# Per-chunk loading of attention operands, position rows scaled once, and a different use of PSUM banks in a two-layer network on one core

## The edit

- The position rows of the operands were made head by head (four heads on ScalarE, twelve on GpSimd). Now the rows of eight heads at a time are made in four ScalarE operations on 96 partitions during layer 0, kept in DRAM, and loaded by DMA with the rest of an operand. Inputs `slopes`, `pos_rows` and `pick` are laid out for 96 partitions.
- The operands of the first pair of heads are loaded chunk by chunk, each behind the stores of that chunk. The scratch tiles of the split (QV, QR, QP) move out of OPS.
- The ranks of the experts are made by five VectorE operations for each chunk. Sorting has 29 steps, two at each tile, from tile 0.
- The order of the chunks in a pair is 0, 1, 2, 3 (it was 0, 3, 1, 2).
- From tile 44 on, pass A uses banks 0, 1 and 6 (it was 0 and 1), and both halves of an expert block's first products use bank 5 (they were in 5 and 6), the second half nine steps behind the first (it was four). The steps at which the blocks stand move.
- The expert bias work is put at steps 17 to 39, in `BIAS_AT`, on TensorE and ScalarE.

```diff
+ROWS8 = POS * H // 2
+
+ORDER = (0, 1, 2, 3)
...
-TURN_AT = {chunk_end(m) - 1 + (3, 4, 5, 3)[m % NC]: m for m in range(NC * PAIRS)}
-HEADS_AT = {chunk_end(m) - 1 + LEAD + (15, 11, 11, 11)[m % NC]: m for m in range(NC * PAIRS)}
+TURN_AT = {chunk_end(m) - 1 + 5: m for m in range(NC * PAIRS)}
+HEADS_AT = {chunk_end(m) - 1 + LEAD + 11: m for m in range(NC * PAIRS)}
...
-DOWN_AT = {n + 14: b for n, b in BLOCK_AT.items()}
-FETCH_AT = {n - 18: b for n, b in BLOCK_AT.items()}
+DOWN_AT = {n + 22: b for n, b in BLOCK_AT.items()}
+FETCH_AT = {n - 16: b for n, b in BLOCK_AT.items()}
...
-        QV = ops32[:, 0:2048].rearrange("p (m n) -> p m n", m=4)
-        QR = ops32[:, 2048:4096].rearrange("p (m n) -> p m n", m=4)
-        QP = ops32[:, 4096:7168].bitcast(BF16).rearrange("p (m j n) -> p m j n", m=4, j=3)
+        QV = pr32[:, 0:2048].rearrange("p (m n) -> p m n", m=4)
+        QP = [part.bitcast(BF16).rearrange("p (m j n) -> p m j n", m=2, j=3)[:, m] for part in
+              (w2flat[:, 2 * WQG:2 * WQG + 1536], TG[:, :, :, :].rearrange("p a b n -> p (a b n)")[:, 0:1536])
+              for m in range(2)]
+        RIVAL = u32[:, 512:768].rearrange("p (t e f) -> p t e f", t=TC, e=E)
+        EQUAL = u32[:, 768:1024].rearrange("p (t e f) -> p t e f", t=TC, e=E)
+        PROWS = [w2flat[0:ROWS8, 2 * WQG + 1024 * n:2 * WQG + 1024 * n + 1024].bitcast(BF16) for n in range(2)]
...
+            for n in range(4):
+                sp.wait_ge(rows_made, n + 1)
+                sp.dma_start(all_rows[n // 2, :, n % 2, :], PROWS[n % 2]).then_inc(rows_kept[n % 2], 16)
...
-            with sp.Fori(0, NC) as c:
-                for m in range(4):
-                    side, half = m // 2, m % 2
-                    sp.wait_ge(qk_p2, 4 * c + m + 1)
-                    sp.dma_start(parts[side, :, half * P:half * P + P, ds(c * CH, CH)].rearrange("j f t -> f j t"),
-                                 QP[:, m, :, :]).then_inc(parts_out[m], 16)
...
+                sp.dma_start(OPS[0:POS, h % 4, :, :], all_rows[h // 8, POS * (h % 8):POS * (h % 8) + POS, :, :]).then_inc(
+                    opa_in[h // 2 % 2], 16)
...
-            for m in range(4):
-                sp.wait_ge(parts_out[m], 16 * NC)
-            load(0)
-            load(1)
+            sp.wait_ge(rows_kept[0], 32)
+            sp.wait_ge(rows_kept[1], 32)
+            for c in range(NC):
+                cols = slice(CH * c, CH * c + CH)
+                for m in range(4):
+                    side, half = m // 2, m % 2
+                    sp.wait_ge(qk_p2, 4 * c + m + 1)
+                    sp.dma_start(parts[side, :, half * P:half * P + P, cols].rearrange("j f t -> f j t"),
+                                 QP[m]).then_inc(parts_out[m], 16)
+                sp.wait_ge(parts_out[0], 16 * c + 16)
+                sp.wait_ge(parts_out[2], 16 * c + 16)
+                for h in range(2):
+                    sp.dma_start(OPS[0:POS, h, :, cols], all_rows[0, POS * h:POS * h + POS, :, cols]).then_inc(first_in[c], 16)
+                    for side in range(2):
+                        row = POS
+                        for first, parts_of, times_of in LOADS[side]:
+                            rows = HD * parts_of * times_of
+                            src = parts[side, first:first + parts_of, HD * h:HD * h + HD, cols]
+                            if times_of > 1:
+                                src = src.broadcast_to([times_of, HD, CH])
+                            sp.dma_start(OPS[row:row + rows, h, side, cols], src).then_inc(first_in[c], 16)
+                            row += rows
...
+            for m in range(4):
+                sp.wait_ge(parts_out[m], 16 * NC)
             load(2)
             load(3)
...
-                    rows(2 * p + 2)
-                    rows(2 * p + 3)
...
+            act.wait_ge(scl, 6)
+            act.wait_ge(cast_in, 32)
+            for n in range(4):
+                if n >= 2:
+                    act.wait_ge(rows_kept[n % 2], 16)
+                act.activation(PROWS[n % 2], POSR[:, n % 2, :], ACT.Copy, scale=SCL[:, n % 2, n // 2:n // 2 + 1])\
+                    .then_inc(rows_made, 1)
...
-            first_of(0)
-            first_of(1)
...
-                act.activation(TH[:, b % 2, half], PS[5 + f][:, 0:SLOTS], ACT.Tanh, scale=0.851 / WS,
+                act.activation(TH[:, b % 2, half], PS[5][:, 0:SLOTS], ACT.Tanh, scale=0.851 / WS,
...
+            def rank(c):
+
+                tiles = slice(TC * c, TC * c + TC)
+                own = LG[:, tiles, :].unsqueeze(3).broadcast_to([P, TC, E, E])
+                other = LG[:, tiles, :].unsqueeze(2).broadcast_to([P, TC, E, E])
+                lower = TAB[:, E * NT + 32:].rearrange("p (e f) -> p e f", e=E).unsqueeze(1).broadcast_to([P, TC, E, E])
+                dve.wait_ge(lg_copied, TC * c + TC)
+                if c == 0:
+                    dve.wait_ge(table_in, 16)
+                else:
+                    dve.wait_ge(ranked, 5 * c)
+                dve.tensor_tensor(RIVAL, other, own, ALU.is_gt).then_inc(ranked, 1)
+                dve.tensor_tensor(EQUAL, other, own, ALU.is_equal).then_inc(ranked, 1)
+                dve.wait_ge(ranked, 5 * c + 2)
+                dve.tensor_tensor(EQUAL, EQUAL, lower, ALU.mult).then_inc(ranked, 1)
+                dve.wait_ge(ranked, 5 * c + 3)
+                dve.tensor_tensor(RIVAL, RIVAL, EQUAL, ALU.add).then_inc(ranked, 1)
+                dve.wait_ge(ranked, 5 * c + 4)
+                dve.tensor_reduce(RANK[:, tiles, :], RIVAL, AX.X, ALU.add).then_inc(ranked, 1)
...
+                if c:
+                    rank(c - 1)
+            rank(NC - 1)
...
-            for e in range(E):
-                rival = LG[:, :, e:e + 1].broadcast_to([P, NT, E])
-                if e:
-                    step(dve.tensor_tensor(TMP[:, :, 0:e], rival[:, :, 0:e], LG[:, :, 0:e], ALU.is_gt))
-                if e < E - 1:
-                    step(dve.tensor_tensor(TMP[:, :, e + 1:E], rival[:, :, e + 1:E], LG[:, :, e + 1:E], ALU.is_ge))
-                if e:
-                    step(dve.tensor_tensor(RANK[:, :, 0:e], RANK[:, :, 0:e], TMP[:, :, 0:e], ALU.add))
-                if e < E - 1:
-                    step(dve.tensor_tensor(RANK[:, :, e + 1:E], RANK[:, :, e + 1:E], TMP[:, :, e + 1:E], ALU.add))
...
-                if 3 <= n < 18:
-                    slots(n - 3)
+                for k in (2 * n, 2 * n + 1):
+                    if k < SORTED:
+                        sort(k)
...
-                bank = PS[tile % 4] if tile < WIDE else PS[tile % 2]
+                bank = PS[tile % 4] if tile < WIDE else PS[(0, 1, 6)[tile % 3]]
...
-                last = mm(PS[5 + f][:, SLOTS * part:SLOTS * part + SLOTS], W1B[b % 2][:, wp, col:col + P],
+                last = mm(PS[5][:, SLOTS * part:SLOTS * part + SLOTS], W1B[b % 2][:, wp, col:col + P],
...
+                if p == 0 and tile == OFF[c]:
+                    pe.wait_ge(first_in[c], 16 * 14)
                 if tile % PER_PAIR == 0:
-                    pe.wait_ge(opa_in[p % 2], 16 * 12 * (p // 2 + 1))
-                    if p >= 2:
-                        pe.wait_ge(opa_rows, 4 * p - 4)
-                    else:
-                        pe.wait_ge(first_rows, 4 * p + 4)
+                    wait(pe, opa_in[p % 2], 16 * 14 * ((p + 1) // 2))
                 if tile < WIDE:
                     wait(pe, a_reduced, tile - 3)
                 else:
-                    pe.wait_ge(a_reduced, tile - 1)
-                bank = PS[tile % 4] if tile < WIDE else PS[tile % 2]
+                    pe.wait_ge(a_reduced, tile - 2)
+                if tile == WIDE:
+                    pe.wait_ge(sorting, SORTED)
+                bank = PS[tile % 4] if tile < WIDE else PS[(0, 1, 6)[tile % 3]]
...
```

More of the change, by code:

```diff
@@ L90 @@
 END_PAIRS = [2 * c + r for c in ORDER for r in range(2)]
+MARKED, GAP, PLACED, EXPERTS_KNOWN, WEIGHED, SORTED = 1, 6, 19, 22, 28, 29
 END_AT = {650: 0, 655: 1, 661: 2, 665: 3, 675: 4, 679: 5}
-ADD_AT = {FIRST_BLOCK + EVERY * BLOCKS + 28 + 3 * n: t
+ADD_AT = {FIRST_BLOCK + EVERY * BLOCKS + 24 + 3 * n: t
           for n, t in enumerate([2 * q + r for q in END_PAIRS for r in range(2)])}
 GATHERS = 6
+BIAS_AT = {17 + 2 * k: k for k in range(NC + NT // 2)}
 BANK7 = sorted([(n, 0, m) for n, m in TURN_AT.items()] + [(n, 1, m) for n, m in HEADS_AT.items()]
@@ L276, in build @@
             sem("y_ready"), sem("ye_ps"), sem("ye_copied"), sem("carry"), sem("ot_ps"))
-        hot, count_ps, chain, slots_done, xr_high, xr_low = (
-            sem("hot"), sem("count_ps"), sem("chain"), sem("slots_done"), sem("xr_high"), sem("xr_low"))
+        count_ps, sorting, xr_high, xr_low = (
+            sem("count_ps"), sem("sorting"), sem("xr_high"), sem("xr_low"))
+        rows_made, ranked = sem("rows_made"), sem("ranked")
+        rows_kept = [sem("rows_kept0"), sem("rows_kept1")]
+        first_in = [sem(f"first_in{c}") for c in range(NC)]
         half_added = sem("half_added")
@@ L396, in fetch_block @@
```

(107 more changed lines are left out.)

198 lines of the change are left out of this document (93 added, 105 removed).

## The program it belongs to

```python
xn = layernorm(x)
s = linear_attention(xn)                      # layer 0, 16 heads of 16
x = x + s * silu(ternary_ffn(xn))
xn = layernorm(x)
# layer 1, attention: 16 heads of 16, causal, ALiBi bias
scores = einsum('bqhd,bkhd->bhqk', q, k) / sqrt(16)
scores = where(causal, scores + slopes[:, None, None] * (pos_k - pos_q), -1e9)
s = (softmax(scores) @ v) @ out_w.T + out_b
# layer 1, experts: 8 of them, the top 2 for each token
logits = xn @ gate_w.T + gate_b
top_vals, top_idx = top_k(logits, 2); routing = softmax(top_vals)
for e in range(8):
    h = xn @ w1[e].T + b1[e]
    y = h[:, 0::2] * sigmoid(1.702 * h[:, 0::2]) * (h[:, 1::2] + 1)
    out += (y @ w2[e].T + b2[e]) * sum(routing * (top_idx == e))
x = x + s * silu(out)
```

## Where the time went without the edit

| | |
|---|---|
| time, median of 3 | 993.84 us (988.03 to 995.57) |
| profiled execution, its own time | 991.38 us |
| its span | 989.6 us, mean granted clock 0.909 |
| TensorE (PE) busy | 810.1 us, 82% |
| VectorE (DVE) busy | 636.4 us, 64% |
| ScalarE (ACT) busy | 499.2 us, 50% |
| GpSimd (POOL) busy | 314.4 us, 32% |

### Its profile

One profiled execution on the slowest core, in us unless ns is written; L12 is line 12 of the kernel. 1 busy time (PEld: TensorE's weight loads), 2 busy tenths in 40 slices (PEclk: granted clock), 3 DMA queues, 4 the chain that ended last, 5 costly groups with the idle time before them and its releaser, 6 DMA issues.

```text
span 989.6 us, 13782 instructions
## 1 busy us (share of the span) xinstructions
PE 810.1 (82%) x4909; PEld 390.3 (39%) x4910; DVE 636.4 (64%) x1197; ACT 499.2 (50%) x1030; POOL 314.4 (32%) x363
## 2 busy tenths in 40 slices
PE   4584579906779989998999999999999895888996
PEld 2243254504214444444544444444444431223443
DVE  5999997566646666666566667566666664863121
ACT  2342317852546555655565655565665562546241
POOL 2766873141740060042006006002400615420111
PEclk9797879957779999999999999999999997979695
DMA  9401302332222234315223522521452112112000
GB/s 324 161 0 65 106 22 85 128 119 77 105 96 55 54 90 94 97 55 109 63 64 101 104 65 68 104 76 44 120 96 54 57 46 75 49 33 86 22 33 32
DMA packets 72393, 80.03 MB, mean 81 GB/s; under 512 B 33562, under 2 KB 56021, under 8 KB 72197
## 3 DMA queue, kind: packets, MB, share of 16 engines
q1 hardware_dynamic: 67660, 68.84, 25.2%
q0 software_dynamic: 3296, 8.62, 2.8%
q10 hardware_dynamic: 1368, 1.70, 0.6%
HBM read 34.22 MB, written 26.74 MB: 62 GB/s over the span
## 4 chain that ended last, share of the span: by engine, by line
PE 56%; DVE 24%; issue 8%; ACT 3%; DMA 3%; POOL 3%; SPq 1%; another core or an unknown queue 1%; POOLq 0%; ACTq 0%; DVEq 0%
PE bank L1466 13%; PE bank L1424 11%; DVE PM L1163 10%; PE bank L1444 8%; PE bank L1361 5%; PE bank L1371 4%; PE bank L1481 3%; DVE PR L960 3%; PE bank L1256 2%; PE bank L1508 2%; DMA OPS<-qk_parts 2%; PE bank L1299 2%; DVE YT L1062 2%; PE bank L1427 1%; POOL XT L580 1%
## 5 line engine op out<-in xcount | busy, mean ns | idle before, releaser
L1163 DVE TENSOR_REDUCE PM<-bank 128x1 f32<-128x512 f32 (+3 forms) x640 | 369.8, 607 | 234.5 <-PE bank L1427 143.2
L811 ACT ACTIVATE PR<-bank 128x512 f32<-128x512 f32 (+3 forms) x640 | 332.0, 536 | 324.3 <-PE bank L1444 152.4
L1424 PE MATMUL bank<-OPS 108*128 108x512 bf16 (+3 forms) x640 | 231.4, 365 | 82.0 <-DVE PM L1163 41.1
L1444 PE MATMUL bank<-OPS 111*128 111x512 bf16 (+3 forms) x640 | 229.7, 361 | 5.5 <-ACT PR L811 3.5
L1466 PE MATMUL bank<-PR,VS 128*17 128x512 f32 (+3 forms) x1280 | 160.0, 551 | 0.6 <-ACT PR L811 0.4
L540 POOL TENSOR_TENSOR NP<-NM,NIL 128x8 bf16<-128x8 f32 x32 | 6.5, 202 | 449.1 <-DVE NM L1171 447.6
L1424 PEld LDWEIGHTS bank<-OPS 108*128 108x128 bf16 x640 | 64.4, 101 | 205.7 <-DVE PM L1163 132.4
L1361 PE MATMUL bank<-WB 128*128 128x256 f16 x552 | 90.7, 272 | 0.0
L527 POOL TENSOR_TENSOR OPS<-POSR,SCL 12x2048 bf16<-12x2048 bf16 x24 | 87.8, 3680 | 7.6 <-PE bank L1447 7.6
L1444 PEld LDWEIGHTS bank<-OPS 111*128 111x128 bf16 x640 | 64.0, 100 | 44.6 <-ACT PR L811 17.3
L1361 PEld LDWEIGHTS bank<-WB 128*128 128x128 f16 x552 | 49.5, 99 | 44.6 <-issue 22.3
(11 more groups left out here) (187 smaller groups left out, 980.7 us busy)
## 6 DMA issues: line engine op xcount, KB each, us to landing
qk_parts<-OPS SPq DMA_DIRECT2D x16, 384.0 KB, 3.6
OPS<-qk_parts SPq DMA_DIRECT2D x32, 192.0 KB
x_rows<-PR SPq DMA_DIRECT2D x23, 256.0 KB, 3.8
WB<-W1H SPq DMA_DIRECT2D x23, 256.0 KB, 2.4
WB<-W1L SPq DMA_DIRECT2D x23, 256.0 KB, 2.4
WB<-in_w SPq DMA_DIRECT2D x23, 256.0 KB, 2.7
y_rows<-XT SPq DMA_DIRECT2D x23, 256.0 KB, 2.2
OPS<-qk_parts SPq DMA_DIRECT2D x32, 128.0 KB
```

Of the source, the lines that this page charges most:

```text
L811: act.activation(PR[:, tile % RING, off:CH], PS[2 + tile % 2][:, off:CH], ACT.Exp).then_inc(b_exped, 1)
L1163: dve.tensor_reduce(PM[:, c % 2, j, xq, gg:gg + 1], bank[:, 0:width], AX.X, ALU.max).then_inc(a_reduced, 1)
L1424: last = mm(bank[:, 0:width], OPS[0:ROWS_A, h % 4, 0, P * (TC * a + xq):P * (TC * a + xq) + P], OPS[0:ROWS_A, h % 4, 1, CH * gg:CH * gg + ...
L1444: last = mm(bank[:, off:CH], OPS[0:ROWS_B, h % 4, 1, P * k:P * k + P], OPS[0:ROWS_B, h % 4, 0, CH * b + off:CH * b + CH], start=True, stop ...
```

## Forecast, written ahead of the run

VectorE was to set the pace from pass A's start, with TensorE having little slack in the long stage. Sum: 994 - 18 (gap) - 5 (block wait) + 7 (layer 0) - 11 (third bank) = 967 us, range 945 to 986.

## Measured

Run time went up by 2.2%.

| | before | after |
|---|---|---|
| median | 987.99 us (10 runs) | 1011.11 us (10 runs) |
| profiled span, mean granted clock | 989.6 us, 0.909 | 1007.1 us, 0.885 |

The ratio is 1.0225, with a 95% interval of 1.0192 to 1.0258: slower by 2.3%, where 967 us had been forecast from a kernel before of 994 us, a ratio of 0.973.

What follows compares the result with a forecast made beforehand.

Steps and rivals of the forecast that it cites:

- The first tile starts about 202 us: Start of pass A: first tile needs only chunk 0, so it starts when VectorE has ranked the last chunk, about 202 us.
- the delay of the projections: Before pass A: 18 DMA issues a chunk, some 15 us, delay stores of chunks 2 and 3 and ScalarE by about 5 us.
- From there 34 us to pass B: Start of pass A: VectorE's 44 tiles and 29 sorting steps take about 34 us; pass B starts near 236 us, not 259.5.
- Net gain of 18 us in the gap: Last projection to pass B: earlier first tile, less about 5 us of delayed stores and ScalarE, gains 18 us net.
- The wait of 5.1 us before the first block goes: Before the first expert block: sorting and scatters end sooner, so the 5.1 us wait should go, another 5 us gained.
- Seven us lost in layer 0: Layer 0: four 2.0 us copies and a store wait precede ScalarE's second chunk; about 7 us lost.
- A third bank takes away 11 us: Long stage: a third bank takes about a third of TensorE's 34.7 us wait for VectorE ahead of pass A, 11 us.

## Looking back

### Why the prediction was wrong

**The main cause, which the prediction didn't have.** For the long stage, in which both passes run, the prediction counted only the third bank, 11 us gained, and put the moved fetches of the expert blocks at nothing. The change set these fetches six steps behind the loads of the next pair's operands (steps 132 and 126; both at step 126 before, the fetch first). Both go through one queue. Behind 14 loads the transposing fetch took 7.7 us to issue instead of 1.3, and the rows of maxima, needed at once by pass B, stood behind it: TensorE waited 44.5 us for them in six places, and a pair of heads took 90.4 us instead of 84.5. With nothing changed but the step of the loads, eight later, so that fetch and maxima rows go first, the ratio to the kernel before fell from 1.0225 to 1.000. By these ratios that is all of what was lost against the kernel before.

It is about half of the miss, since a ratio of 0.973 had been forecast. The other half is that the start gained nothing, as told below, and that a pair of heads still takes 86.5 us with the later loads, where it took 84.5 before, in spite of the third bank. About 4 us a pair are a wait for the loads themselves (24.3 us in six places). Both halves of a block's first products in one bank, and the position rows among the loads, are in that kernel too, and no run separates them.

A slow fetch behind the loads is not the fault by itself. There is one for each pair in the kernel before (issue of 5.0 us at 380 us) and with the later loads (8.0 us at 380 us) as well, and no wait for it is listed in either. What cost time was how soon the fetched block, and the maxima rows behind it, were needed.

The listed wait alone would have misled. With the maxima rows issued from another queue, their wait was gone and the ratio stayed at 1.0214, because TensorE then waited 30.5 us for the block itself, which landed 14 us after its issue. The page "DMA: Bandwidth & Descriptors" of the Trainium skill, section "Queues, rings and completion order", says that SyncE and ScalarE each own a row of rings, and that on each DMA engine descriptors are consumed in ring order. The traces agree: the small DMAs in ScalarE's ring escaped the loads (44.5 us of waits became none), the fetch in SyncE's ring did not (14 us to landing). The order of the chunks was not what slowed the long stage: with the old order put back on the changed kernel the period of a pair was 91.7 us and the ratio 1.0361.

**"The first tile starts about 202 us."** VectorE began to reduce it at 218.2 us (230.5 before). The step that failed is a term of the sum: the prediction saw that one chunk's 18 DMA issues take some 15 us of queue time, and put the delay of the projections at 5 us. The first store of each chunk was issued at 167.9, 183.7, 198.5 and 213.2 us, 14.7 to 15.8 us apart, where the chunks had been 10.9 to 12.8 us apart before. The queue set the pace: The stores stood behind the loads of the chunk before, ScalarE waited for them before it could reuse their places (7.3 us in all, 4.0 us before), and TensorE waited for ScalarE. The last value product ended at 211.8 us. With the loads whole, behind all stores, it ended at 194.1 us: the delay is 17.7 us.

**"From there 34 us to pass B."** It took 51.9 us, to 270.1 us, and here the start lost all it had. From tile 24 of pass A to the start of pass B the changed kernel needs 27 us, the kernel before 12. The change put the products of the expert biases there. Four of them take 2.00 us, at a granted clock of 0.50 of full speed, its lower level of 1.2 GHz; they took 0.92 us before, at tiles up to 23, in a stretch at 1.00:

```profile
238.78 0.92 PE bank L1404 x4
```

TensorE had been busy for 1.1 of the 8 us from 212 to 220; the clock was 0.50 until 236, 0.93 for the next 8 us, in which TensorE was busy for 4.3, and 0.50 again from 244 to 268, where it was busy for 22.2 of the 24 us. VectorE, which the prediction took for the pace of this stage, was busy for 8.7 of them. That is the step that failed: TensorE's share was left out. Products on 128 rows instead of 8 came with a clock of 0.71 there, and took 11.1 us in all for 15.6, but pass B started no sooner, at 272.7 us. Longer stops of VectorE, which the profile gives to no known queue, stood in the way (11.7 us for 7.0), so what else bounds this stage stays open.

**"Net gain of 18 us in the gap."** The loading by chunks itself is worth about that: with whole loads pass B began 16.7 us later and the kernel took 13.3 us longer. That the size fits is in part luck, as the delay inside it was 17.7 us and not 5. And the 18 us were set against the kernel before, where nothing was left of them: at tile 88 of pass A the two kernels are level, 312.5 and 313.2 us. The likely reasons are the rest of the change, the copies in layer 0, the bias products at the lower clock, and all 29 sorting steps in pass A, of which 15 stood there before; no run takes the copies or the sorting steps out alone.

**"The wait of 5.1 us before the first block goes."** It wasn't a wait for a block. VectorE and ScalarE both stood still there for something that the profile gives to no known queue, and such stops stand in the changed kernel's trace too, 4.9 us at 236.7 and 3.0 us at 283.6.

**"Seven us lost in layer 0."** Nearly so: the first store of the first chunk of layer 1 was issued at 167.9 us instead of 162.5, 5.4 us later. The copies took 7.8 us of ScalarE, with a wait of 4.0 us for the store of the first one. The row:

```profile
L699 ACT ACTIVATE WB<-POSR,SCL 96x2048 bf16<-96x2048 bf16 x4 | 7.8, 1994 | 4.0 <-DMA position_rows<-WB 4.0
```

With whole loads only 1.6 us of this were left at the last value product, 194.1 us for 192.5.

**"A third bank takes away 11 us."** The mechanism was right: with two banks instead of three, in the kernel with the maxima rows in ScalarE's queue, the kernel took 1030.34 us for 1009.71, 20.6 us more. In the profiled executions it was 16.4 us, of which 10.4 lie between tiles 88 and 568, the stage that the 11 us were meant for. That the number fits there is luck in part. The estimate took a third of one line of waits; TensorE's idle time ahead of pass A's products fell from 82.0 to 11.4 us in the whole change, and the wait behind the loads, which is in both kernels of this comparison, took up a part of the gain.

**What the prediction did not count and the change gained.** The last pair's pass B and all behind it ran faster. Granted clock of the stretches from the start of that pass, before, after, and in the changed kernel with the old order of chunks and the old groups of gathers (stretch, its length, busy time of PE, PEld, DVE, ACT and POOL, then PEclk, DMA share, GB/s):

```profile
863.00:964.00 101.00, 90.67 (x452) 38.44 (x450) 34.89 (x67) 47.34 (x98) 15.71 (x23) 0.83 0.14 46
```
```profile
899.00:981.00 82.00, 76.37 (x452) 32.90 (x450) 35.25 (x68) 47.17 (x98) 9.06 (x16) 1.00 0.13 44
```
```profile
904.00:996.00 92.00, 80.71 (x460) 34.64 (x459) 35.99 (x71) 47.32 (x99) 17.48 (x25) 0.93 0.16 52
```

The same work took 19 us less at a clock of 1.00 instead of 0.83. Order and gathers together account for about 10 us of it, since the kernel that has them back needs 92 us, at 0.93, in one trace of each. What gives the rest, no run shows.

The sum in the profiled executions, after less before: +0.7 us at tile 88, +36.6 at the start of the last pair's pass B, +17.0 at its end, +17.5 at the end of the span. In the kernel with the later loads the same marks are +1.1, +9.6, -10.0 and -9.5, in an execution 4.6 us faster than that kernel's median.

### What to carry to other kernels

A queue is an engine with an order of its own: when the steps of a schedule are moved, lay the issues of each queue side by side before and after, and look at what small, urgent transfer now stands behind a large one that nobody needs yet. When a wait is found on such a queue, ask whether the next transfer behind the large one will be late as well: here moving the small transfer gave nothing (1.0225 to 1.0214), and moving the large ones gave 2.3%. Work put into an idle place of TensorE should be priced at the clock which that place is granted, here half.

### What the runs showed of the hardware that was not expected

- The issue of a transposing DMA isn't constant. Most took 1.3 us. The first one behind the 12 loads of a pair (64 to 192 KB each) took 4.6 to 5.2 us in the kernel before, behind 14 loads 7.7 us in the kernel after, and 5.3 to 9.5 us in the kernels of the experiments. Two that stood in the chain of waits landed 12.2 and 14.1 us after their issue began, with a median of 3.5 us over all 23 in the kernel before.
- Products of 128x256 in float32 with 8 rows of weights in use took 636 ns on average at the start of pass A, with 128 rows 481 ns. The granted clock of 244 to 268 us was 0.50 with the one and 0.71 with the other. In the kernel before, with 128 rows, they took 388 ns.
- With the issue of 56 small DMAs moved to ScalarE, each stretch of 40 tiles without loads took 41.5 us instead of 39.3, although ScalarE is busy half of the time.
